# One product for queries and keys, gate logits carried in the value and read products, and a new order of the group steps

## The edit

- Queries and keys: Wq and Wk are folded once, with their biases and the centring of the layernorm, into one matrix `qk_s`. A group then has one product y (500 columns) in place of two, one copy of y out of PSUM in place of two with bias, and the scores take y against mT.
- Gate: the gate weights are folded through the values, so that the value product has 144 columns for each tile instead of 128 and the read product 136. The logits come from small VectorE operations; the normalized second layernorm `xf`, its turn, the copy of it and the gate product are gone from part 1.
- h + m moves from one VectorE operation (`add_m`) to four ScalarE activations; the bias of the values moves into the folded weights, and ScalarE scales the values straight out of PSUM.
- Token numbers come from a table that is made once; ScalarE writes them in place of GpSimd. The four routing DMAs of a group are split in pairs over two steps.
- The order of every engine's step is new, with lags from -2 to 5; the step is written out for every group in place of a loop over pairs.
- The nine points where slots ran between the last group steps are gone: all slots come behind the last step on every engine. The table of the late slots comes behind slot 4.
- Values and read share two banks; m is turned in the keys' bank, x in that of h.
- The loads of x for groups 2 and 3 are issued ahead of those of the expert weights.

Shown are the new lines of every step and the functions that matter; lines that fall away are mostly left out.

```diff
--- before.py
+++ after.py
...
+    DG = D + E
+    DV = D + 2 * E
...
-        slot_banks = conv_bank + [h_bank, q_bank, k_bank, read_bank, turn_bank]
+        y_bank = pb("y_bank")
+        read_banks = ctx.enter_context(nc.psum_tensor("read_banks", [128, TILES, 256], FP32))
+        score_bank = [y_bank, k_bank]
+        values_out = read_banks[0:HALF]
+        fold = [read_banks[:, 2 * b:2 * b + 2, :].rearrange("p j c -> p (j c)") for b in range(PER)]
+        rank_out = read_banks[0:HALF, TILES - 1, DV:DV + (TILES + 1) * E].rearrange("p (j e) -> p j e", e=E)
+        table_out = [bank[0:1, 0:2 * TABLE].rearrange("p (r n) -> p r n", r=2) for bank in (conv_bank[1], fold[1])]
...
-        LAST_LAG = 4
+        LAST_LAG = 5
         STEPS = GROUPS + LAST_LAG
-        PEELED = 6
-
-        def run_part1(eng, step):
-            for s in range(PEELED):
+        FIRST = -2
+
+        def run_part1(step):
+            for s in range(FIRST, STEPS):
...
-        AT = (1, 1, 1, 1, 3, 3, 2, 2, 2)
-        BESIDE = 20
-        assert sum(AT) <= BESIDE
...
+            def up_h(g):
+
+                pool.wait_ge(rstd1_ready, g.count(1, 1))
+                pool.tensor_tensor(up1[0:HALF, g.of(2)], norm1[0:HALF, g.of(2), :, 1], one_s[0:HALF, :], ALU.add)\
+                    .then_inc(up1_ready, 1)
+
...
+            def route(g, j):
+                if j == 0:
+                    pool.wait_ge(token_written, g.count(1, 1))
+                    pool.wait_ge(rstd2_ready, g.count(1, 1))
+                    pool.wait_ge(place_ready, g.count(1, 1))
+                pool.indirect_dma_start(
+                    out=routed, out_offset=bass.IndirectOffsetOnAxis(ap=row_at[:, g.of(2), j:j + 1], axis=0),
+                    in_=rows[:, g.of(2), j, :], in_offset=None,
+                    bounds_check=PADDING + 127, oob_is_err=False).then_inc(routed_out[g.of(2)], 16)
 
...
+            slots = slot_steps(step2)
...
             def step(t, s):
...
+                if s == 19:
                     taken_slots()
...
+                if in_groups(s, 5):
+                    route(t + -5, 2)
+                    route(t + -5, 3)
                 if in_groups(s, 2):
...
+                    norm_h(t + -2)
+                if in_groups(s, 1):
+                    sum_tap(t + -1, 1)
+                if in_groups(s, 2):
+                    up_h(t + -2)
+                if in_groups(s, 1):
+                    sum_tap(t + -1, 2)
+                    sum_tap(t + -1, 3)
                 if in_groups(s, 3):
...
+                    norm_h2(t + -3)
+                if in_groups(s, 4):
+                    route(t + -4, 0)
+                    route(t + -4, 1)
...
+            run_part1(step)
+            slots(PEELED2)
             run_part2(step2)
...
+            def add_m(g, half):
+                act.wait_ge(up1_ready, g.count(1, 1))
+                if g.at_least(2):
+                    act.wait_ge(h2_ready, g.count(1, -1))
+                for j in range(2 * half, 2 * half + 2):
+                    ins = act.activation(hm[0:HALF, g.of(2), j, :], tiles_of(h_bank)[:, j, :], ACT.Identity,
+                                         bias=norm1[0:HALF, g.of(2), j, 0:1], scale=up1[0:HALF, g.of(2), j:j + 1])
+                if half:
+                    ins.then_inc(hm_ready, 1)
...
+            def number(g):
+                if g.at_least(2):
+                    act.wait_ge(routed_out[g.of(2)], g.uses(2, 16 * TILES))
+                act.activation(rows[0:HALF, g.of(2), :, TOKEN].bitcast(UINT32), tokens[0:HALF, g.offset, :], ACT.Copy)\
+                    .then_inc(token_written, 1)
...
             def exps(g, b):
                 act.wait_ge(max_ready[b], g.count(1, 1))
@@ -658,36 +679,29 @@
...
             def scale_values(g):
                 act.wait_ge(rden_ready, g.count(1, 1))
...
+                act.wait_ge(v_mm, g.count(1, 1))
+                act.wait_ge(gate_m_ready, g.count(1, 1))
                 if g.at_least(2):
                     act.wait_ge(read_mm, g.count(1, -1))
                 for j in range(TILES):
...
+                    ins = act.activation(vs[0:HALF, g.of(2), j, :], values_out[:, j, 0:DG], ACT.Copy,
                                          scale=rden[0:HALF, g.of(2), j:j + 1])
                 ins.then_inc(vs_ready, 1)
...
+            slots = slot_steps(step2)
...
             def step(t, s):
...
+                if in_groups(s, -1):
+                    copy_xT(t + 1)
+                if s == 0:
                     scale_values_weights()
...
                 if in_groups(s, 2):
...
+                    exps(t + -2, 0)
                     exps(t + -2, 1)
...
                     scale_values(t + -2)
...
                 if in_groups(s, 0):
                     tanh(t, 3)
+                if s == 1:
+                    copy_key_weights()
+                if in_groups(s, 0):
                     tanh(t, 4)
+                    tanh(t, 5)
                 if in_groups(s, 1):
                     normalize_h(t + -1)
                 if in_groups(s, 0):
...
+                    tanh(t, 6)
+                if in_groups(s, 1):
+                    add_m(t + -1, 0)
+                    copy_mT(t + -1)
+                if in_groups(s, -1):
+                    tanh(t + 1, 0)
+                    tanh(t + 1, 1)
+                if s == 0:
+                    copy_turned_weights()
+                if in_groups(s, 1):
+                    add_m(t + -1, 1)
+                    copy_y(t + -1)
+                if in_groups(s, 2):
+                    number(t + -2)
+                if in_groups(s, -1):
+                    tanh(t + 1, 2)
...
+            run_part1(step)
+            slots(PEELED2)
             run_part2(step2)
...
+            def centre_weights():
+
+
+                dve.wait_ge(fold_means, 1)
+                dve.tensor_tensor(w_c[:, :], w_in[:, :], fold[0][:, 0:2 * D + E], ALU.subtract)\
+                    .then_inc(fold_centred, 1)
+                dve.wait_ge(fold_centred, 1)
+                dve.scalar_tensor_tensor(qk_w[:, :], b_in[:, :], 1.0 / D, w_c[:, 0:2 * D], ALU.mult, ALU.add)\
+                    .then_inc(fold_centred, 1)
+
...
+            def gate_of_m(g):
+
+                dve.wait_ge(std1_ready, g.count(1, 1))
                 dve.wait_ge(v_mm, g.count(1, 1))
...
+            def gate_of_h2(g):
+                dve.wait_ge(gate_m_ready, g.count(1, 1))
+                dve.tensor_tensor(gate_h2[0:HALF], values_out[:, :, D:DG], gate_m[0:HALF], ALU.add)\
...
+            def choose_scaled(g):
+                dve.wait_ge(h2_ready, g.count(1, 1))
+                dve.wait_ge(rstd2_ready, g.count(1, 1))
+                dve.tensor_tensor(scaled[0:HALF], gate_h2[0:HALF],
+                                  rows[0:HALF, g.of(2), :, RSTD:RSTD + 1].to_broadcast((HALF, TILES, E)),
+                                  ALU.mult).then_inc(choice_steps, 1)
...
+            slots = slot_steps(step2)
...
             def step(t, s):
                 if in_groups(s, 3):
...
+                    maxima(t + -3, 0)
+                if in_groups(s, 4):
+                    choose_scaled(t + -4)
+                if in_groups(s, 3):
+                    maxima(t + -3, 1)
+                if in_groups(s, 1):
+                    mul(t + -1, 1)
+                if s == 1:
+                    centre_weights()
+                if s == 2:
+                    copy_gate_weights()
+                if in_groups(s, 3):
+                    gate_of_m(t + -3)
                 if in_groups(s, 2):
...
+                    stats_h(t + -2)
                 if in_groups(s, 3):
                     divide(t + -3)
+                if in_groups(s, 1):
+                    mul(t + -1, 2)
                 if in_groups(s, 2):
                     moments_h(t + -2)
...
                 if in_groups(s, 4):
                     choose_logits(t + -4)
                     choose_top(t + -4)
                     choose_is_top(t + -4)
                     choose_ramp(t + -4)
                     choose_first(t + -4)
+                if s == 17:
+                    end_table(0)
+                if in_groups(s, 1):
+                    mul(t + -1, 3)
+                if in_groups(s, 4):
                     choose_one(t + -4)
...
+                if in_groups(s, 1):
                     mul(t + -1, 4)
                 if in_groups(s, 3):
                     add_read(t + -3)
...
+                if in_groups(s, 1):
+                    mul(t + -1, 5)
+                if s == 2:
+                    centre_values()
                 if in_groups(s, 3):
+                    gate_of_h2(t + -3)
                     stats_h2(t + -3)
...
+                if in_groups(s, 1):
+                    mul(t + -1, 6)
                 if in_groups(s, 3):
                     moments_h2(t + -3)
...
                 if in_groups(s, 4):
                     place_ranks(t + -4)
...
+                if in_groups(s, 1):
+                    add_tap5(t + -1)
```

(120 more changed lines are left out.)

429 lines of the change are left out of this document (113 added, 316 removed).

## The program it belongs to

```python
def _L0_tok_ref(x, weights):                     # 7 taps, valid positions only
    patches = conv_general_dilated_patches(...)  # xu: the 7 shifted inputs
    w = jnp.tanh(jnp.einsum('blc,dck->bkdl', x[:, -L:, :], weights))
    return transpose(jnp.sum(xu * w, axis=1))

def _L0_attn_ref(minibatch, Wk, bk, Wq, bq, Wv, bv):
    keys = minibatch @ Wk + bk
    queries = minibatch @ Wq + bq
    values = minibatch @ Wv + bv
    logits = jnp.einsum('btk,bsk->bts', queries, keys)
    logits = jnp.where(mask[None, :, :], -jnp.inf, logits)   # causal
    probs = jax.nn.softmax(logits, axis=1) / sqrt(128)       # over t, the queries
    return minibatch + jnp.einsum('bts,bsv->btv', probs, values)

def _L0_ffn_ref(x, W1, b1, W2, b2, Wg, bg):
    idx = jnp.argmax(xf @ Wg + bg, axis=-1)
    for e in range(8):                           # each token takes its one expert
        y = relu(xf @ W1[e] + b1[e]) @ W2[e] + b2[e]
        out = jnp.where((idx == e)[:, None], y, out)

h = _L0_tok_ref(x, L0_tok_weights)
h = h + _L0_attn_ref(_layernorm(h), ...)
h = h + _L0_ffn_ref(_layernorm(h), ...)
```

## Where the time went without the edit

| | before |
|---|---|
| median of 3 runs | 385.11 us (384.94 to 387.49) |
| time of the profiled execution | 386.64 us |
| its span in the trace | 384.6 us |
| PE / DVE / ACT / POOL busy | 89% / 73% / 69% / 66% |
| chain that ended last, by engine | PE 38%, issue 20%, DVE 16%, POOL 15%, ACT 6% |
| mean granted TensorE clock | 0.975 of full |

### Its profile

One profiled execution on the slowest core, in us unless ns is written; L12 is line 12 of the kernel. 1 busy time (PEld: TensorE's weight loads), 2 busy tenths in 40 slices (PEclk: granted clock), 3 DMA queues, 4 the chain that ended last, 5 costly groups with the idle time before them and its releaser, 6 DMA issues.

```text
span 384.6 us, 8056 instructions
## 1 busy us (share of the span) xinstructions
PE 342.4 (89%) x1921; PEld 243.9 (63%) x1921; DVE 282.2 (73%) x956; ACT 264.9 (69%) x727; POOL 255.7 (66%) x380
## 2 busy tenths in 40 slices
PE   7889989999998998998999999758787999999960
PEld 5336647565574664765657657455675799999950
DVE  0878897878887797888788888863755677777740
ACT  3667859777787885887878778657553577777730
POOL 3354365785866868668578586755477777777771
PEclk9999999999999999999999999988998999999995
DMA  7910000110100101011010000024023434333210
GB/s 188 369 44 3 28 29 27 28 50 14 50 27 28 46 29 34 27 34 48 20 34 27 7 20 27 0 68 103 12 65 108 123 99 108 93 104 103 75 40 0
DMA packets 28843, 22.51 MB, mean 59 GB/s; under 512 B 4499, under 2 KB 26390, under 8 KB 28688
## 3 DMA queue, kind: packets, MB, share of 16 engines
q1 hardware_dynamic: 24528, 13.90, 13.4%
q0 software_dynamic: 4288, 8.30, 6.6%
HBM read 13.29 MB, written 9.48 MB: 59 GB/s over the span
## 4 chain that ended last, share of the span: by engine, by line
PE 38%; issue 20%; DVE 16%; POOL 15%; ACT 6%; DMA 1%; DVEq 1%; POOLq 1%; ACTq 0%
POOL routed L531 8%; PE conv_bank L1121 5%; DVE prod L776 4%; PE conv_bank L1254 4%; PE conv_bank L1230 4%; POOL norm L499 3%; ACT m L620 3%; PE q_bank L1142 3%; DVE stats L853 3%; DVE hm L814 2%; PE conv_bank L1246 2%; PE conv_bank L1241 1%; PE h_bank L1230 1%; ACT conv_bank L612 1%; PE h_bank L1254 1%
## 5 line engine op out<-in xcount | busy, mean ns | idle before, releaser
L1121 PE MATMUL conv_bank<-xT,tokw 128*128 128x500 f32 x224 | 110.7, 593 | 6.9 <-DVE prod L776 5.9
L776 DVE TENSOR_TENSOR prod<-conv_bank,xT 128x500 f32<-128x500 f32 x112 | 73.7, 670 | 15.6 <-ACT conv_bank L612 14.1
L558 POOL DMA_INDIRECT out_dram<-done_rows,tl x70 | 68.2, 974 | 21.6 <-issue 14.3
L531 POOL DMA_INDIRECT routed<-rows,row_at x64 | 63.4, 991 | 23.7 <-issue 23.7
L612 ACT ACTIVATE conv_bank<-conv_bank 128x500 f32<-128x500 f32 x112 | 64.5, 576 | 13.0 <-PE conv_bank L1121 13.0
L516 POOL TENSOR_TENSOR prod<-prod 128x500 f32<-128x500 f32 x48 | 59.8, 1245 | 10.3 <-DVE prod L776 7.2
L1121 PEld LDWEIGHTS conv_bank<-xT,tokw 128*128 128x128 f32 x224 | 36.5, 190 | 28.4 <-issue 16.3
L985 DVE TENSOR_TENSOR res<-tl,b_s 128x128 f32<-128x128 f32 x70 | 20.4, 292 | 21.3 <-PE conv_bank L1230 10.2
L703 ACT ACTIVATE xs<-tl 128x128 f32<-128x128 f32 x70 | 33.9, 484 | 0.0
L620 ACT ACTIVATE m<-h_bank,norm 125x128 f32<-125x128 f32 x64 | 24.0, 456 | 12.9 <-POOL norm L501 12.9
L675 ACT ACTIVATE xf<-rows 125x128 f32<-125x128 f32 x64 | 26.2, 483 | 0.0
(11 more groups left out here) (206 smaller groups left out, 869.8 us busy)
## 6 DMA issues: line engine op xcount, KB each, us to landing
tl<-routed SPq DMA_DIRECT2D x70, 65.5 KB, 1.9
x_in<-in_x_dram SPq DMA_DIRECT2D x16, 256.0 KB, 2.9
out_dram<-done_rows,tl POOLq DMA_INDIRECT x70, 2.3
w_s<-in_L_ffn_W_dram SPq DMA_DIRECT2D x1, 1024.0 KB, 5.8
w_s<-in_L_ffn_W_dram SPq DMA_DIRECT2D x2, 512.0 KB, 7.2
b_s<-in_L_ffn_b_dram SPq DMA_DIRECT2D x1, 1024.0 KB, 8.8
routed<-rows,row_at POOLq DMA_INDIRECT x64, 2.4
routed<-padding_rows SPq DMA_DIRECT2D x9, 65.5 KB
```

Of the source, the lines that this page charges most:

```text
L531: pool.indirect_dma_start(out=routed, out_offset=bass.IndirectOffsetOnAxis(ap=row_at[:, g.of(2), j:j + 1], axis=0), in_=rows[:, g.of(2), j ...
L558: pool.indirect_dma_start(out=out_rows, out_offset=bass.IndirectOffsetOnAxis(ap=tl[:, j.of(RING), TOKEN:ROW].bitcast(UINT32), axis=0), in_ ...
L776: dve.tensor_tensor(prod[:, g.of(2), k].rearrange("p (b t) -> p b t", b=PER), w, xT[:, g.of(2), :, k:k + L], ALU.mult).then_inc(conv_mul, 1)
L1121: pe.matmul(conv_bank[n][:, 0:GT], tokw[:, k, :], xT[:, g.of(2), :, TAPS - 1:TX], start=True, stop=True).then_inc(conv_mm, 1)
```

## On the chip

The edit saved 8.5% of the run time.

The kernel after takes 353.5 us (median, 352.4 to 354.21), the kernel before 386.3 us in the same comparison (384.94 to 388.04): ratio 0.9146, 95% interval 0.9093 to 0.9199, so 33 us less. The profiled execution of after took 353.81 us, its span is 352.1 us.

The account below looks back on a forecast made before the run. PE was taken to bound part 1, with four engines close after the change, at 13.5 us a group. From 385 us: 33 off for groups, 22 added for slots, 18 off for the drain, 2 for folding: 358 us, range 346 to 370.

Parts of the forecast that it names:

- The sum: Whole kernel: 385 - 33 (groups) + 22 (slots) - 18 (drain) + 2 (folding of the weights) = 358 us.
- The second sum, by stages: Check of the total: taps end near 225 us, bare drain about 30, slots 70 * 1.28 = 90, some 13 for the rest.
- PE bounds part 1, and less work for PE shortens a group: Part 1: PE busy 56.9 of 60 us; with its work cut, a group takes 13.5 us, 2.1 less.
- The terms for PE: PE per group: 14.7 us less 1.0 (500-column product), 1.0 (gate product), 0.6 (turn of xf), plus 0.2: about 12.3.
- GpSimd at 12.8 us, which no cut of PE touches: Part 1, per group: POOL stays near 11.3 us busy, and 12.8 with 0.37 us of issue before each of four routing DMAs.
- VectorE at 12.1 us: Part 1, per group: DVE's 13.0 us loses two wide additions of 0.69 each, gains some four tiny operations: about 12.1.
- The 17 slots: Slots moved behind the last groups: up to 22 us more, against a drain some 18 us shorter because no longer shared.
- The loss case: Part 1: shared PSUM banks form a chain, a group still takes 15.4 us, kernel about 389 us; chance of slower 0.03.
- Part 2 at 1.28 us a slot: Part 2 goes at the pace of POOL's scatter, (59.3 + 18.6)/61 = 1.28 us a slot.

## Looking back

### Why the prediction was right, and where its reasons were not

**The main cause.** The kernel went from 386.3 to 353.5 us because a group of part 1 went from 15.1 and 16.3 us in turn to 13.12 us. This took both halves of the change. The cut of PE's work and of ScalarE's copies alone, in the old order, brought 1.2% (381.5 us beside 386.9), and PE then stood idle 8.4 of 60 us. The new order with PE's query product, four turns and gate products put back as extra matmuls (ScalarE and VectorE kept their cut work) brought 2.7% (376.2 us). Together they bring 8.5%, more than the two alone: with the old order's waits gone, PE's removed work is worth 22.7 us (376.2 - 353.5).

**The time.** Forecast were 358 us in 346 to 370, and it is 353.5. The sum took 33 us off for the groups and gave 6 back for the slots, the drain and the folding of the weights. Measured at the last sum of h, the groups with the folding bring 33.1 us (246.71 to 213.61 us), and the rest to the end grows by 0.6 us (137.9 to 138.5). That the total came out this near is in part luck: the sum put all of the gain down to removed work, where more than that was needed. A group fell by 2.6 us from the mean of 15.7 and not by 2.1, but not in all 16, as the first ones were shorter already: over the fifteen distances it was 34.2 us, of which the later start takes back 1.1. The second sum, by stages, had the taps end at 225 us, then 30 for the drain, 90 for the slots and 13 for the rest. The last sum of h came at 214, the first slot's turn on PE 30 us later (243.4), the outputs of the slots took 90 (253.5 to 343.2), and what is left, filling and end, 19. There too the errors had opposite signs.

**PE bounds part 1, and less work for PE shortens a group.** This step failed as put. Cutting PE's query product, the turn of the second layernorm and the gate product (with eight columns of h in place of the logits), in the old order with its broken bank rotation, left the groups at 15.0 to 16.1 us. Two things of the order held them. The first is the rotation of the three tap banks in PSUM, which started anew with the parity of the group, so that every second group PE's weight load waited 1.2 us for a multiply only two taps back. The old kernel written out with an unbroken rotation, all else as before, took 378.8 us beside 387.0, ratio 0.978; written out without it, it took what it took before (ratio 1.0004). These 8.2 us are most of the 11 that the new order brings with PE's work put back; the 2.6 between 378.8 and 376.2 are within what the two intervals leave open, though the groups too are shorter in the traces, 14.80 us beside 15.1. The forecast took the 0.9 us a group by which PE was idle as slack of a full engine; more than half of it, 3.7 of 6.2 us in 120, was this wait in every second group, and the list of waits had it. The second is a loop through GpSimd's queue: row numbers, four routing DMAs, normalization of the next group, h + m, and the row numbers again. With the cut and the rotation a group took 14.88 us; with the DMAs issued a step later and four buffers of rows, 13.80. The buffers were not tried alone. They remove a wait of VectorE for the landing of the rows, 0.9 us a group, but in the trace at 14.88 us h + m waits another 1.1 us for m right behind it, so that the loop is what the evidence points to and not quite what it proves. The gain shows in the distance of the groups and not in the kernel's time, which stayed at 374 us: the first slot between the last groups then waited 11.00 us for its rows, and all of it was given back. The new kernel has no slots there. What takes the last 0.7 us, from 13.80 to 13.12, was not tried.

**The terms for PE.** The forecast for what PE needs in a group was 14.7 us, less 2.6 for the removed work, plus 0.2 for wider values: 12.3. With GpSimd out of the way (one tap sum left out) the new group took 12.73 us with PE busy throughout, and with the removed work put back 14.80, also with PE busy throughout. So the work is worth 2.07 us a group, not 2.6. The forecast took the busy time of lines, and instructions of PE overlap: on the chain that ended last, with the tap sum left out, a product of 500 columns takes 0.84 us until the next one begins and a turn of m 0.43, where the forecast had 1.0 and 0.6.

**GpSimd at 12.8 us, which no cut of PE touches.** This was right in kind and close in size, and it is what bounds part 1 of the new kernel: from 80 to 200 us its queue waited for no other engine and took 13.13 us a group, and without one of its three tap sums the kernel took 346.7 us and the group 12.73. The forecast had added 0.7 us for four engines that are close, to 13.5; it was 0.3.

**VectorE at 12.1 us.** Busy it is 58.14/60 * 13.12 = 12.7 us. The addition of tap 5 takes 1.50 us where it took 0.65 before, see below. As GpSimd waited for nothing, this is not seen to cost the group anything; no run took it away alone.

**The 17 slots.** These ran between the last groups and now stand behind them. Forecast was 22 us for that, less 18 for a drain no longer shared, 4 in all. The old kernel with all slots behind took 394.4 us beside 386.9, so 7.5: the bare old drain was longer than forecast, with PE busy 3.0 and 5.4 of 10 us in two stretches of it, at a granted clock of 0.50. The new kernel gives 7.1 back (145.6 us from the last sum of h to the end against 138.5), so nothing of it is seen in the total; which part of the change does that was not tried. That these two cancelled is luck.

**The loss case** was that shared PSUM banks would tie the new order into a chain of 15.4 us a group. It did not happen: PE's waits in the new part 1 are of 0.9 us at most, and the groups take 13.12 us.

**Part 2 at 1.28 us a slot** held (70 outputs issued from 253.5 to 343.2 us, 1.30 us apart), but PE is full there too, with 20.00 of 20.00 us busy from 270 to 290 us, so it can't be said which of them sets the pace.

### What to carry to other kernels

Before work is taken off an engine that looks full, look at one instruction that comes once an iteration: if its distances alternate, or are longer than the engine's busy time in one iteration, a wait of the order may set the pace, and a cut then mostly turns into idling, as it did here (8.4 of 60 us idle). Banks should rotate over the whole loop and not start anew with it. A queue that both issues slow DMAs and feeds the next iteration should issue those of an older iteration, whose inputs are long ready, so that it does not wait in front of what the others need. Check then that there are enough buffers (in the old order, with two, later DMAs brought the groups to 20.5 us) and that nothing further on waits for the DMAs. Judge such a move by the iteration first and by the total second, since a later stage can give back all of it.

### What the runs showed of the hardware

A VectorE addition of two SBUF operands was stretched by GpSimd. From the timeline of after:

```profile
117.59 2.63 POOL L534 TENSOR_TENSOR prod<-prod 128x500 f32<-128x500 f32 x2
118.29 0.68 DVE L778 TENSOR_TENSOR prod<-conv_bank,xT 128x500 f32<-128x500 f32 x1
...
119.25 1.50 DVE L783 TENSOR_TENSOR prod<-prod 128x500 f32<-128x500 f32 x1
```

GpSimd's sums run from 117.59 to 120.22 us. The multiply, with one operand in PSUM, takes its 0.68 us beside them; the addition, with both in SBUF, begins at 119.25 and ends at 120.75, some 0.5 us after GpSimd's sums. With one tap sum less on GpSimd it took 0.67 us, and before the change 0.65 in the steady groups; in both the sums lay elsewhere. Not every instruction of GpSimd does it: the next addition of two SBUF operands, at 121.06, took its usual 0.67 us beside GpSimd's power on 125x4 elements (1.01 us from 120.94). The Trainium skill, "SBUF — State Buffer", section "Who interferes with whom", says that a DVE instruction with two SBUF inputs contends with a GpSimd instruction that reads SBUF, and one with at most one SBUF input, outside the two-port modes, does not; the trace agrees with both halves for these wide operations (1.50 us against 0.68).

The granted clock fell to 0.50, the lower of its two levels (1.2 of 2.4 GHz), in drains where PE was idle for part of the time: in two stretches of 10 us of the old drain without slots, with PE busy 2.97 and 5.37 us, and from 240 to 250 us in the new kernel. There PE had been busy 3.32 of 10 us in the stretch before, still at 0.98:

```profile
230.00:240.00 10.00, 3.32 (x28) 2.84 (x26) 4.60 (x25) 3.52 (x14) 3.89 (x7) 0.98 0.42 98
240.00:250.00 10.00, 5.75 (x20) 3.44 (x21) 5.36 (x30) 2.35 (x7) 7.29 (x13) 0.50 0.10 31
250.00:260.00 10.00, 10.00 (x63) 9.08 (x62) 6.11 (x20) 6.18 (x21) 7.40 (x9) 0.84 0.23 69
```

The first slots run in the last two of these stretches, before the clock is back at 1.00 from 260 us on: a turn of a slot's rows takes PE 0.42 us at 252.47 us and 0.27 at 254.03. So the first slots behind a drain can cost more than the later ones.
